# Field-pair tower: the split of the pairs between two paths, the copies of embeddings within doubles, and the last layer on four tiles

### What does this kernel compute?

```python
e = jnp.stack([tbl_0[ids[:, 0]], ..., tbl_31[ids[:, 31]]], axis=1)      # 2048 x 32 x 64
rows, cols = np.triu_indices(32, k=1)                                   # 496 pairs
p, q = e[:, rows, :], e[:, cols, :]
pij = jnp.einsum('bpe,dpe,bpd->bp', p, kernel, q)                       # kernel 64 x 496 x 64
z = pij @ W.T + b                                                       # 256
h = jnp.concatenate([z, dense_ctx], axis=1)                             # 272
h = jnp.maximum(h @ W_top1 + b_top1, 0.0)                               # 512
h = jnp.maximum(h @ W_top2 + b_top2, 0.0)                               # 256
y = h @ W_top3                                                          # 1
```

### What does the change do?

- `BATCHED_ROWS_OF` takes one more row of doubles: 144 pairs instead of 128 go by batches. A chunk has 88 slots (44 quads) and 36 batches.
- In the four slots of a chunk whose pairs lie within doubles, VectorE made four multiplications of 64x512, as the operands lay in the other half of the partitions. Now DMAs from `emb_t` (four of 64 rows each) put the operands into two unused doubles of `emb`, in the right partitions, and one multiplication of 128x1024 is left. Gathers into these doubles wait until the slot has used them.
- The last layer (256 to 1) was one matmul of 512 columns a term on one output row; it is now four of 128 columns on four tiles of the array, with the copy out and the store over four partitions.
- The order of the work is moved: where the within slots, turns, layers, batches and gathers stand, and by how many units the sums lag.

```diff
--- before.py
+++ after.py
@@ -36,7 +36,7 @@
 
 BATCH_DOUBLES = range(3, 7)
 BATCHED_FIELDS = 2 * len(BATCH_DOUBLES)
-BATCHED_ROWS_OF = range(7, 15)
+BATCHED_ROWS_OF = range(7, 16)
 BATCHED = BATCHED_FIELDS * 2 * len(BATCHED_ROWS_OF)
 OTHER_DOUBLES = [j for j in range(DOUBLES) if j not in BATCH_DOUBLES]
 
@@ -51,7 +51,7 @@
 FIRST_OPERAND = {m: OPERANDS.index((m, 0)) for m in range(1, DOUBLES)}
 
 
-WITHIN_PLACES = {3: 4, 7: 21, 11: 38, 15: 90}
+WITHIN_PLACES = {3: 6, 7: 20, 11: 50, 15: 88}
 
 
 
@@ -76,7 +76,7 @@
 NGROUPS = -(-NQUADS // GROUP_QUADS)
 
 RING = 3
-SUM_LAG = 4
+SUM_LAG = 5
 PROD_BLOCKS = 12
 PROD_QUADS = PROD_BLOCKS // 4
 BATCH_PRODS = 3
@@ -86,19 +86,19 @@
 REDUCE_HOLD = 1
 
 
-TURNS_EARLY = {79: 0, 86: 2, 90: 4}
-TURNS = {10: 6, 21: 8, 27: 10, 38: 12, 59: 14}
-
-LAYERS = (10, 21, 25, 38)
-
-
-FIRST_BATCH_FROM, FIRST_BATCH_EVERY = 12, 2.5
-BATCH_FROM, BATCH_EVERY = 12, 2.3
+TURNS_EARLY = {81: 0, 83: 2, 86: 4}
+TURNS = {8: 6, 17: 8, 24: 10, 44: 12, 60: 14}
+
+LAYERS = (15, 17, 32, 59)
+
+
+FIRST_BATCH_FROM, FIRST_BATCH_EVERY = 13, 2.1
+BATCH_FROM, BATCH_EVERY = 8, 2.1
 
 
 
 GATHER_LEAD, LEAD_FROM = 3, 7
-GATHER_FROM, GATHER_EVERY = 40, 4.6
+GATHER_FROM, GATHER_EVERY = 38, 4.45
 
 
 
@@ -106,7 +106,7 @@
 BATCHED_ROWS = BATCHED // (HALVES * 4)
 SPARE_AT = BATCHED_AT + BATCHED_ROWS
 SPARE = 32 - SPARE_AT
-assert HALVES * 4 * SPARE == DENSE and BATCHED_ROWS % BATCHED_FIELDS == 0
+assert HALVES * 4 * SPARE == DENSE and HALVES * 4 * BATCHED_ROWS == BATCHED
 
 
 NSUMS = NGROUPS * HALVES
@@ -159,9 +159,9 @@
     return (2 * j, 2 * m + half), (2 * j + 1, 2 * m + half)
 
 
-def batched_row(m, c):
-
-    half, n = divmod(((m - BATCHED_ROWS_OF[0]) * 2 + c) * BATCHED_FIELDS, 4 * BATCHED_ROWS)
+def batched_row(m, c, r):
+
+    half, n = divmod(((m - BATCHED_ROWS_OF[0]) * 2 + c) * BATCHED_FIELDS + r, 4 * BATCHED_ROWS)
     return half, n // BATCHED_ROWS * 32 + BATCHED_AT + n % BATCHED_ROWS
 
 
@@ -173,9 +173,9 @@
             rows[(quad // GROUP_QUADS * HALVES + half) * P + n % 4 * 32 + quad % GROUP_QUADS] = pair_index(*pair)
     for m in BATCHED_ROWS_OF:
         for c in range(2):
-            half, row = batched_row(m, c)
             for r in range(BATCHED_FIELDS):
-                rows[(NSUMS - HALVES + half) * P + row + r] = pair_index(2 * BATCH_DOUBLES[0] + r, 2 * m + c)
+                half, row = batched_row(m, c, r)
+                rows[(NSUMS - HALVES + half) * P + row] = pair_index(2 * BATCH_DOUBLES[0] + r, 2 * m + c)
     return rows
 
 
@@ -199,6 +199,12 @@
     kind, i, which = unit
     return SLOTS[which][0] if kind == "slot" else which[0]
 
+
+
+
+WITHIN_SLOT = {m: SLOTS.index((m, None)) for m in WITHIN_PLACES}
+WITHIN_AT = {3: 0, 7: 0, 11: 10, 15: 14}
+WITHIN_UNTIL = {j + n: m for m, j in WITHIN_AT.items() for n in range(2)}
 
 UNITS = [units(i) for i in range(NCHUNKS)]
 ALL_UNITS = [unit for order in UNITS for unit in order]
@@ -316,7 +322,12 @@
 
 
         h2_sb = sums_sb[:, 0:H2 // P, :]
-        y_sb = h1_sb[0:1, 0, :]
+        y_sb = h1_sb[0:P:QUARTER, 0, 0:COLS // 4]
+
+
+
+        within_sb = {m: emb[:, at:at + 2, :, :, :].rearrange("p j t f e -> p j (t f e)")
+                     for m, at in ((m, OTHER_DOUBLES.index(j)) for m, j in WITHIN_AT.items())}
 
 
         w_cols_sb, w1_sb = h1_sb[:, 0:D1 // P, :], h1_sb[:, D1 // P:, :]
@@ -350,6 +361,7 @@
 
         s_gathered_first = [[sem(f"s_gathered_first{n}_{j}") for j in BATCH_DOUBLES] for n in range(2)]
         s_gathered = [sem(f"s_gathered{j}") for j in OTHER_DOUBLES]
+        s_within = {m: sem(f"s_within{m}") for m in WITHIN_PLACES}
         s_turned = sem("s_turned")
         s_emb_t = sem("s_emb_t")
         s_bilinear = sem("s_bilinear")
@@ -420,16 +432,41 @@
                 if piece == 0:
                     sp.dma_start(ids_sb[:, first:, :], ids[:, first:, :]).then_inc(s_ids[1], 16)
 
-
-            for i in range(NCHUNKS):
+            def copy_within(i, m):
+
+                sp.wait_ge(s_emb_t, TURN_OF[i, m] + 1)
+                if m == 7:
+
+                    sp.wait_ge(s_prod, i * NSLOTS + WITHIN_SLOT[3] + 1)
+                for half, by in enumerate((slice(EMB, P), slice(0, EMB))):
+                    for rows, double in zip((slice(0, EMB), slice(EMB, P)), within_doubles(m, half)):
+                        sp.dma_start(within_sb[m][rows, half, 0:cols(i)],
+                                     emb_t[by, double, 0:cols(i)]).then_inc(s_within[m], 16)
+
+            def copy_dense(i):
+
                 at = CHUNKS[i][0] * P
                 sp.wait_ge(s_sums_out, (i + 1) * NSUMS)
                 for b in range(8):
                     row = 32 * (b % 4) + SPARE_AT
                     sp.dma_start(sums_sb[row:row + SPARE, NSUMS - HALVES + b // 4, 0:cols(i)],
                                  dense_t[b * SPARE:(b + 1) * SPARE, at:at + cols(i)]).then_inc(s_dense, 16)
+
+            def store(i):
+                at = CHUNKS[i][0] * P
                 sp.wait_ge(s_layer_out, (i + 1) * NOUTS)
-                sp.dma_start(out[:, at:at + cols(i)], y_sb[:, 0:cols(i)]).then_inc(s_stored, 16)
+                sp.dma_start(out[:, at:at + cols(i)].rearrange("o (q n) -> (o q) n", q=4),
+                             y_sb[:, 0:cols(i) // 4]).then_inc(s_stored, 16)
+
+            for kind, i, which in PROGRAM:
+                if kind == "turn":
+                    for j in range(which[0], sum(which)):
+                        if j in WITHIN_PLACES:
+                            copy_within(i, j)
+                elif kind == "join":
+                    copy_dense(i)
+                elif kind == "layer" and which == NOUTS - 1:
+                    store(i)
             sp.wait_ge(s_stored, NCHUNKS * 16)
 
         @block.gpsimd
@@ -448,6 +485,9 @@
                         pool.wait_ge(s_bilinear, int(GATHER_FROM + GATHER_EVERY * ((i - 1) * DOUBLES + j)))
                     elif j >= LEAD_FROM:
                         pool.wait_ge(*turned(0, j - GATHER_LEAD))
+                    if i > 0 and j in WITHIN_UNTIL:
+
+                        pool.wait_ge(s_prod, (i - 1) * NSLOTS + WITHIN_SLOT[WITHIN_UNTIL[j]] + 1)
                     if j not in BATCH_DOUBLES:
 
                         if i > (1 if j < LOOKED_UP else 0):
@@ -531,7 +571,7 @@
                     nc.scalar.activation(h2_sb[:, m, 0:n], source, ACT.Relu,
                                          bias=b2_sb[:, m:m + 1]).then_inc(s_layer_out, 1)
                 else:
-                    nc.scalar.activation(y_sb[:, 0:n], source[0:1, :], ACT.Copy).then_inc(s_layer_out, 1)
+                    nc.scalar.activation(h1_sb[:, 0, 0:n // 4], source[:, 0:n // 4], ACT.Copy).then_inc(s_layer_out, 1)
 
             def reduce(i, m, t, c):
 
@@ -540,11 +580,11 @@
                 if REDUCE_USE[i, (m, t, c)] == 2 * BATCHES_TO[i]:
 
                     wait(act, s_joined, i)
-                half, row = batched_row(m, c)
                 for f in range(BATCHED_FIELDS):
+                    half, row = batched_row(m, c, f)
                     products = batch_prod[:, use % BATCH_PRODS, c, f * EMB:(f + 1) * EMB]
                     last = nc.scalar.activation(products, products, ACT.Copy,
-                                                accum_out=batch_sums[:, t, half, row + f:row + f + 1])
+                                                accum_out=batch_sums[:, t, half, row:row + 1])
                 last.then_inc(s_reduced, 1)
 
             act.wait_ge(s_consts, 4)
@@ -608,10 +648,9 @@
                 dve.wait_ge(s_bilinear, g + 1)
                 if j is None:
 
-                    for half, by in enumerate((slice(EMB, P), slice(0, EMB))):
-                        for rows, double in zip((slice(0, EMB), slice(EMB, P)), within_doubles(m, half)):
-                            last = nc.vector.tensor_tensor(prod[rows, at + half, 0:n], bilinear[rows, bank + half, 0:n],
-                                                           emb_t[by, double, 0:n], ALU.mult)
+                    dve.wait_ge(s_within[m], 16 * 4 * (i + 1))
+                    last = nc.vector.tensor_tensor(prod[:, at:at + 2, 0:n], bilinear[:, bank:bank + 2, 0:n],
+                                                   within_sb[m][:, :, 0:n], ALU.mult)
                 else:
                     last = nc.vector.tensor_tensor(prod[:, at:at + 2, 0:n], bilinear[:, bank:bank + 2, 0:n],
                                                    emb_t[:, j:j + 1, 0:n].to_broadcast([P, 2, n]), ALU.mult)
@@ -799,8 +838,14 @@
                         pe.wait_ge(s_layer_out, i * NOUTS + term + 1)
                         weights, x = w2_sb[:, term, (k - H1_OUTS) * P:(k - H1_OUTS + 1) * P], h1_sb[:, term, 0:n]
                     else:
+
                         pe.wait_ge(s_layer_out, i * NOUTS + H1_OUTS + term + 1)
-                        weights, x = w3_sb[:, term:term + 1], h2_sb[:, term, 0:n]
+                        for q in range(4):
```

(5 more changed lines are left out.)

### What does the profiler show before the change?

One profiled execution on the slowest core, in us unless ns is written; L12 is line 12 of the kernel. 1 busy time (PEld: TensorE's weight loads), 2 busy tenths in 40 slices (PEclk: granted clock), 3 DMA queues, 4 the chain that ended last, 5 costly groups with the idle time before them and its releaser, 6 DMA issues.

```text
span 781.1 us, 29696 instructions
## 1 busy us (share of the span) xinstructions
PE 757.5 (97%) x11812; PEld 285.9 (37%) x11812; DVE 627.5 (80%) x584; ACT 552.8 (71%) x4181; POOL 466.4 (60%) x494
## 2 busy tenths in 40 slices
PE   4989999999999999999999999999999999999998
PEld 1333333333343333333343333333343333333333
DVE  5597989998968479999885659999985659999950
ACT  0105898989916499999904669999932669999942
POOL 6777777777777777777777777777777500000000
PEclk9999999999999999999999999999999999999999
DMA  7951111111111111111111111111111100000000
GB/s 202 322 213 30 28 29 30 28 30 30 28 31 29 27 30 28 30 30 28 30 32 27 29 29 28 31 29 28 30 30 28 24 1 3 3 3 2 3 3 1
DMA packets 20222, 31.16 MB, mean 40 GB/s; under 512 B 8754, under 2 KB 9522, under 8 KB 19572
## 3 DMA queue, kind: packets, MB, share of 16 engines
q0 software_dynamic: 15616, 16.02, 10.6%
q1 hardware_dynamic: 2008, 10.10, 3.6%
q10 hardware_dynamic: 2460, 3.15, 1.4%
HBM read 29.23 MB, written 0.01 MB: 37 GB/s over the span
## 4 chain that ended last, share of the span: by engine, by line
PE 85%; DVE 7%; issue 3%; ACT 2%; DMA 1%; POOL 1%; DVEq 0%; SPq 0%
PE bilinear L718 35%; PE sums L761 18%; PE bilinear L732 13%; PE bilinear L804 12%; DVE prod L616 3%; PE bilinear L695 3%; PE bilinear L650 3%; ACT batch_prod L546 2%; DVE prod L613 2%; DMA sums_sb<-looked_ids 1%; PE sums L744 1%; DVE batch_prod L627 1%; DVE w_comb_sb L596 1%; POOL emb L461 1%; ACT sums_sb L516 0%
## 5 line engine op out<-in xcount | busy, mean ns | idle before, releaser
L546 ACT ACTIVATE batch_prod<-batch_prod 128x64 f32<-128x64 f32 x2048 | 489.7, 245 | 31.2 <-DVE batch_prod L627 30.9
L616 DVE TENSOR_TENSOR prod<-bilinear,emb_t 128x1024 f32<-128x1024 f32 x352 | 417.0, 1219 | 94.5 <-PE bilinear L718 91.4
L461 POOL DMA_INDIRECT emb<-table,ids_sb x360 | 339.8, 944 | 110.0 <-issue 108.2
L546 ACT ACTIVATION_READ_ACCUMULATOR batch_prod<-batch_prod 128x1 f32 x2048 | 392.0, 191 | 0.0
L718 PE MATMUL bilinear<-emb_t,k_sb 64*32 64x512 f32 x5888 | 366.4, 590 | 6.3 <-DVE prod L613 2.8
L761 PE MATMUL sums<-prod,row_sel 64*32 64x512 f32 x2944 | 196.8, 590 | 2.3 <-DVE prod L616 1.8
L718 PEld LDWEIGHTS bilinear<-emb_t,k_sb 64*32 64x32 f32 x5888 | 110.3, 106 | 205.0 <-issue 157.5
L627 DVE TENSOR_TENSOR batch_prod<-bilinear,emb_first 128x1024 f32<-128x1024 f32 x128 | 155.9, 1218 | 11.1 <-PE bilinear L732 9.8
L461 POOL DMA_INDIRECT emb_first<-table,ids_sb x128 | 125.6, 981 | 43.0 <-issue 38.2
L732 PE MATMUL bilinear<-k_sb,emb_t 64*32 64x512 f32 x2048 | 137.0, 590 | 1.4 <-DVE prod L613 1.4
L761 PEld LDWEIGHTS sums<-prod,row_sel 64*32 64x32 f32 x2944 | 56.8, 107 | 102.9 <-issue 91.3
(11 more groups left out here) (33 smaller groups left out, 107.8 us busy)
## 6 DMA issues: line engine op xcount, KB each, us to landing
emb<-table,ids_sb POOLq DMA_INDIRECT x360, 2.4
emb_first<-table,ids_sb POOLq DMA_INDIRECT x128, 2.5
k_sb<-k_slots SPq DMA_DIRECT2D x2, 896.0 KB, 7.7
k_sb<-k_slots SPq DMA_DIRECT2D x1, 1600.0 KB, 17.7
batch_prod<-table ACTq DMA_DIRECT2D x6, 250.0 KB
k_sb<-k_slots SPq DMA_DIRECT2D x1, 1408.0 KB, 13.6
k_sb<-k_slots SPq DMA_DIRECT2D x1, 1088.0 KB, 10.3
sums_sb<-looked_ids SPq DMA_DIRECT2D x2, 512.0 KB, 9.1
```

What stands on the lines that cost most here:

```text
L461: nc.gpsimd.indirect_dma_start(fields_of(i, j, t)[:, f % 2, :], None, tables[f], bass.IndirectOffsetOnAxis(ap=ids_sb[:, start + t, f:f + 1 ...
L546: last = nc.scalar.activation(products, products, ACT.Copy, accum_out=batch_sums[:, t, half, row + f:row + f + 1])
L616: last = nc.vector.tensor_tensor(prod[:, at:at + 2, 0:n], bilinear[:, bank:bank + 2, 0:n], emb_t[:, j:j + 1, 0:n].to_broadcast([P, 2, n]), ...
```

### How long did it take before?

| | |
|---|---|
| time, median of 3 | 784.68 us (783.74 to 785.62) |
| the profiled execution | 783.31 us, its span 781.1 us |
| PE (TensorE matmul) | 757.5 us busy, 97% |
| DVE (VectorE) | 627.5 us, 80% |
| ACT (ScalarE) | 552.8 us, 71% |
| POOL (gathers) | 466.4 us, 60% |
| granted TensorE clock | full in all 40 slices |
| DMA | 31.16 MB, mean 40 GB/s |

### Faster or slower?

Change in run time: +0.41%.

The changed kernel takes 788.31 us (median of 13 runs, 785.55 to 791.2), the kernel before 785.41 us (13 runs, 783.04 to 786.56). The ratio is 1.0041, with a 95% interval of 1.0025 to 1.0057: 0.4% slower. The forecast was 775 us. The profiled execution took 790.02 us, 788.2 of them its span; that is 1.7 us above the median.

The account below looks back on a forecast made before the run. TensorE, busy in 97% of the span, was taken to bound the kernel. Its work saved 12 us and VectorE's relief 4.5, less 7 given back in the first chunk: 9.5 us less, 775 us, between 766 and 784.

Parts of the forecast that it names:

- in the second to fourth chunk the layers' 21 us of TensorE let ScalarE catch up: Chunks 1 to 3: ScalarE becomes the limit between layers, but the layers' 21 us of TensorE let it catch up.
- TensorE's own work falls by 12 us, and so does the time.: Whole kernel: slots and quads exchanged for batches save 6.9 us of TensorE, the smaller last layer 5 us; counted as -12 us.
- VectorE saves 1.5 us in each within slot, 4.5 us in the second to fourth chunk.: In 16 within slots one multiplication replaces four, saving VectorE 1.5 us each; chunks 1 to 3 gain about 1.5 us each.
- 2 us of waiting for the first copy.: First chunk: within copies are issued only a few units before their slots, behind the last weight loads; estimated 2 us lost.
- The first chunk gives back about 5 us: First chunk, without layers: ScalarE's 36 batches at 3.9 us plus turn copies make some 145 us where 138 stood; about 5 lost.
- The strongest way to the other side: ScalarE also fills in chunks 1 to 3, losing 5 us each, VectorE's gain lost: near 788 us; chance of slower 0.09.

### Why was the prediction wrong: the slack of ScalarE was counted over a chunk, and TensorE's savings were taken as time?

The main cause of the measured 0.4% is that the 16 additional pairs (four more batches a chunk) put more sums (activations with an accumulated output) on ScalarE than its queue could take in time: 2304 instead of 2048 in the whole kernel, 57 us more busy time. With the sums cut back to about the old number (2016, the rest left out) and everything else of the change kept, the kernel took 773.2 us instead of 788.3. With 128 pairs in the old order of work, and the copies and the new last layer kept, it took 774.4 us, against 784.2 before. So the copies and the last layer gain 9.8 us, and the additional pairs with their order of work cost 13.9. The forecast was a gain of 7.5 us for copies and last layer, and of 1.9 us for the pairs (6.9 us of TensorE's work less 5 us in the first chunk). Alone, without the copies and the new last layer, the pairs and their order took 807.7 us.

- **The step that failed: "in the second to fourth chunk the layers' 21 us of TensorE let ScalarE catch up", so that its additional sums cost nothing there.** This turned the sign. From the second chunk to the end the forecast was 14.8 us less than before; measured were 1.4 us more. The first chunk became 5.7 us longer, where 5.3 had been forecast; that these agree is luck, as there the pairs cost more and the copies gained more than forecast. 14 of the 21 us lie ahead of slot 18, where ScalarE had idle time anyway. Afterwards it worked from 297 to 388 us without a gap. At the end of a chunk the copies of the next turns came late, and in the last chunk the join had to wait 3.2 us. Cutting the sums back gained 0.3, 1.8 and 3.4 us in these chunks. It gained 1.6 us more at the end, where the changed kernel runs at half clock behind the join's wait.
- **"TensorE's own work falls by 12 us, and so does the time."** The reduction is real, but the step from work to time failed. Five of the 12 us were the last layer's, and alone they were not on the path: the last layer alone on four tiles gave 783.9 us against 784.2. In the second chunk VectorE's four multiplications of a within slot take 2.79 us at that very place, and TensorE then waited 1.17 us for them. At the end the last layer's matmuls shrank from 1.9 us to twice 0.4, but the second half now waited 0.45 us for ScalarE's copy of the layer ahead, and 0.4 us were left. Nearly 7 of the 12 us were the pairs'. Even with ScalarE's sums cut back the kernel with them was only 1.2 us faster than the one with 128 pairs: in its second chunk TensorE waited 2.1 us for a gather and then ran at half clock.
- **"VectorE saves 1.5 us in each within slot, 4.5 us in the second to fourth chunk."** The mechanism was right; what was missing was the first chunk. With 128 pairs, copies and last layer together shortened the second to fourth chunk by 1.6, 1.5 and 2.6 us, that is 5.7 us, where the forecast for both together was 8.2. They shortened the first by 3.3 us, where it was a loss of 2. The copies alone weren't run.
- **"2 us of waiting for the first copy."** About right in size: VectorE waited 2.9 us for it with 128 pairs, TensorE 1.2 us. In the profiled execution of the changed kernel the waits were 4.1 and 1.9 us, and a half clock followed.
- **"The first chunk gives back about 5 us", as ScalarE's work there is longer than the stretch it has.** Right in place, too small against the kernel with 128 pairs: 9.0 us, some 2 of them the late first copy. The 5, and the 138 us that it was set against, came from no row. This chunk has no layers of an earlier one, so nothing slows the supply of batches: one in 3.4 us on TensorE at the densest, while ScalarE needs 16 x 0.243 = 3.9 us. Its additional sums cost up to 6.7 us there. I had counted only how long ScalarE works, not who stands behind it: the copies of the turns share its queue, one came 4 us late, TensorE stood still for 3.8 us beyond its pace and then ran at half clock, which cost a further 1.7 us. The join of that chunk came 2.4 us late for the last sums and itself took 3.5 us instead of 1.9, at half clock.
- **The strongest way to the other side** was named with 788 us: ScalarE full in the second to fourth chunk, 5 us lost in each, longer waits for copies. The mechanism was this one, but more than half of the loss stood in the first chunk. That the time came out there is in part luck: 784.7 - 12 + 15 leaves out the 7 us that the forecast itself gave back in the first chunk. A chance of 0.09 for it was too small, with ScalarE's busy time computed at 151 of 155 us.

Two thoughts formed after the result fell as well. Moving the layers to later slots, so that ScalarE would be fed during them, made the kernel slower (791.2 and 793.3 us): the late copies of turns and the waiting join stayed where they were. And the chain of waits gave ScalarE 43% of the span, yet taking its additional work away gained 15.8 us, 2%: in much of the 91 us in which ScalarE was full, TensorE still started its groups 0.86 us apart, as from 373 to 384 us. What remains open is what the new order of work does by itself with 128 pairs, and whether another order of batches with 144 pairs, thinner in the first chunk, could beat the 128 pairs with the same copies; that wasn't tried.

| span by part, us | first chunk | second | third | fourth | end |
|---|---|---|---|---|---|
| before | 216.3 | 181.6 | 181.6 | 174.9 | 26.7 |
| 128 pairs in the old order, copies and last layer of the change | 213.0 | 180.0 | 180.1 | 172.3 | 26.3 |
| the change | 222.0 | 183.1 | 181.1 | 174.0 | 28.0 |
| the change, sums cut back | 213.3 | 182.9 | 179.3 | 170.6 | 26.4 |

### What carries over to other kernels?

When work moves from the busiest engine to one that is 71% busy, compare the rates in the densest stretch, period by period. Then ask which short and urgent work shares the receiving engine's queue: here a copy of 0.6 us behind four us of sums stopped TensorE. A saving on the busiest engine counts only where no other engine's work stands beside it at that place, so two savings that meet can be worth more together: here the last layer alone gave 0.3 us, with the copies 9.8. The copies alone weren't run. Judge a bound engine by taking its work away, not by its share of the chain. And read the mean granted clock beside the page's row of tenths, where a 9 is 90% or more: it is 9 in every slice of the changed kernel, although the mean was 0.991 and four stretches ran at 0.50.

### What did the runs show of the hardware?

- A stall is paid twice. Behind TensorE's waits of 1.9, 3.6, 2.2 and 3.2 us (to 57, 188, 222 and 760 us) the granted clock was 0.50 in windows that start 1 to 2 us after them. Three groups behind the wait of 3.6 us took 4.3 us instead of 2.6, and the join behind that of 2.2 us 3.5 instead of 1.9. In the kernel before a wait of 1.8 us, before its last join, left the clock at 1.00.
- A change between the small tiles (64 rows by 32 columns) and the full array costs TensorE little. The last group ahead of a piece of layers took 1.00 us instead of 0.86, and the piece's 16 instructions took 7.07 us to the next group. A second piece stands behind turns, which use the full array already, and took 6.96 us. The first group of small tiles behind a piece took 0.88 us. The lines, of the changed kernel:

```profile
243.83 1.07 PE L757 MATMUL bilinear<-emb_t,k_sb 64*32 64x512 f32 x16
244.83 7.13 PE L849 MATMUL bilinear<-sums_sb,w_comb_sb 128*128 128x512 f32 x16
251.90 1.09 PE L771 MATMUL bilinear<-k_sb,emb_t 64*32 64x512 f32 x16
252.78 1.06 PE L757 MATMUL bilinear<-emb_t,k_sb 64*32 64x512 f32 x16
...
255.49 1.09 PE L734 MATMUL bilinear<-ident,emb 128*128 128x128 f32 x8
256.42 7.03 PE L849 MATMUL bilinear<-sums_sb,w_comb_sb 128*128 128x512 f32 x16
263.38 1.09 PE L771 MATMUL bilinear<-k_sb,emb_t 64*32 64x512 f32 x16
```

  So some 0.25 us go in at the change to the full array, and hardly anything on the way back. The Trainium skill, "TensorEngine Tiling (Array Packing)", section "Key Properties", says that changing the tiling mode drains TensorE. The cost on the way in fits that, but the lines can't tell a drain from the load of the larger weights (0.19 us each on the page, instead of 0.11).
- The activations with an accumulated output follow each other every 0.24 us, though their reading of the accumulator (0.19 us) is listed as an instruction of its own: it overlaps the next one.
